# Row turns of a transformer block moved from TensorE to DMA transposes on SyncE's queue

**Trace summary.** One profiled execution on the slowest core, in us unless ns is written; L12 is line 12 of the kernel. 1 busy time (PEld: TensorE's weight loads), 2 busy tenths in 40 slices (PEclk: granted clock), 3 DMA queues, 4 the chain that ended last, 5 costly groups with the idle time before them and its releaser, 6 DMA issues.

```text
span 493.0 us, 12042 instructions; the slowest of 8 cores (488.2 to 493.0 us)
## 1 busy us (share of the span) xinstructions
PE 433.7 (88%) x4410; PEld 294.9 (60%) x4410; DVE 413.7 (84%) x898; ACT 323.2 (66%) x950; POOL 307.5 (62%) x285
## 2 busy tenths in 40 slices
PE   0286787689989999999999999999999999989776
PEld 0254474467755886478755885688568855645332
DVE  5578779999998889597877999999999888989661
ACT  0485179878964696457945797579757975787411
POOL 5236414547884677364981788478847882866881
PEclk9998698888888888888888999999999999989998
DMA  7792412330223021310224022601230223000201
GB/s 219 240 175 77 96 43 60 71 86 2 60 55 103 2 49 44 116 52 1 66 55 140 1 47 47 164 4 41 57 123 1 49 56 113 1 3 1 86 22 64
DMA packets 23290, 33.20 MB, mean 67 GB/s; under 512 B 7296, under 2 KB 8320, under 8 KB 23232
## 3 DMA queue, kind: packets, MB, share of 16 engines
q1 hardware_dynamic: 21024, 32.26, 24.3%
q10 hardware_dynamic: 2208, 0.17, 0.3%
HBM read 15.64 MB, written 4.19 MB: 40 GB/s over the span
## 4 chain that ended last, share of the span: by engine, by line
PE 51%; DVE 16%; POOL 12%; issue 8%; SPq 7%; ACT 4%; DMA 1%; DVEq 0%; POOLq 0%; ACTq 0%
PE wide L506 32%; PE ps_loc L552 5%; PE ps_pt L537 4%; PE ps_prev L520 3%; DVE negm L1411 2%; PE wide L561 2%; DVE prob L1408 2%; POOL prob L1179 2%; POOL msum L1120 2%; PE ps_own L528 2%; POOL qk_s L1108 2%; SPq L423 2%; DVE prob_t L1426 2%; POOL stage L1123 2%; ACT prob L849 1%
## 5 line engine op out<-in xcount | busy, mean ns | idle before, releaser
L849 ACT ACTIVATE prob<-prob,ebias,scales 128x128 f32<-128x128 f32 x256 | 123.0, 489 | 11.0 <-DVE ebias L1413 10.8
L1179 POOL TENSOR_TENSOR prob<-prob,pinv 128x512 f32<-128x512 f32 x64 | 66.8, 1044 | 97.2 <-DVE pinv L1418 96.9
L506 PE MATMUL wide<-xT,wqk 128*128 128x256 f16 x768 | 96.4, 287 | 0.0
L506 PEld LDWEIGHTS wide<-xT,wqk 128*128 128x128 f16 x768 | 78.1, 103 | 14.0 <-DVE wqk L384 1.5
L843 ACT ACTIVATE prob<-ps_prev 128x512 f32<-128x512 f32 x60 | 35.6, 593 | 68.1 <-PE ps_prev L523 67.8
L1108 POOL TENSOR_TENSOR qk_s<-qk_f,qk_s 128x512 f16<-128x512 f32 x32 | 39.5, 1233 | 38.0 <-DVE qk_s L1500 38.0
L1425 DVE TENSOR_TENSOR prob_t<-ps_pt,prev_t 128x512 f32<-128x512 f32 x64 | 42.9, 671 | 13.7 <-PE ps_pt L537 13.5
L1408 DVE COPY_PREDICATED prob<-own_mask,ps_own 128x512 f32<-128x512 int32 x64 | 46.7, 730 | 6.4 <-ACT prob L843 4.2
L506 PE MATMUL wide<-wv,xT 128*128 128x512 f16 x192 | 50.5, 420 | 0.0
L849 ACT ACTIVATION_READ_ACCUMULATOR prob<-prob,ebias,scales 128x1 f32 x256 | 50.2, 196 | 0.0
L506 PE MATMUL wide<-wffn,yT 128*128 128x512 f16 x192 | 48.7, 409 | 0.1
(11 more groups left out here) (235 smaller groups left out, 923.8 us busy)
## 6 DMA issues: line engine op xcount, KB each, us to landing
q_st<-qk_s SPq DMA_DIRECT2D x96, 64.0 KB, 2.0
k_st<-qk_s SPq DMA_DIRECT2D x96, 64.0 KB, 2.0
xin<-L_attn_x SPq DMA_DIRECT2D x8, 512.0 KB, 4.1
stage<-L_attn_x SPq DMA_DIRECT2D x8, 512.0 KB, 4.1
y<-stage SPq DMA_DIRECT2D x16, 256.0 KB, 2.3
stage<-L_attn_qkv_w SPq DMA_DIRECT2D x4, 512.0 KB, 11.4
vals<-L_attn_qkv_w SPq DMA_DIRECT2D x1, 1024.0 KB, 13.0
prob_t<-L_attn_rkv_w SPq DMA_DIRECT2D x1, 512.0 KB, 13.7
```

The source lines that it names most:

```text
L506: mm = pe.matmul(outp, lhs(a, k), rhs(b, k), start=(t == 0), stop=(t == len(terms) - 1))
L849: ins = act.activation(prob[:, slot(g, s), h, :], prob[:, slot(g, s), h, :], ACT.Exp, scale=s_exp, bias=ebias[:, s % 2, h:h + 1], accum_ou ...
L1179: pool.tensor_tensor(prob[:, slot(g, s)], prob[:, slot(g, s)], pinv[:, s % 2].unsqueeze(2).to_broadcast([P, HQ, P]), ALU.mult).then_inc(no ...
```

**Old kernel.**

- time, median of 3 runs: 480.48 us (lowest 479.3)
- span of the profiled execution, slowest core: 493.0 us (spans of the 8 cores 488.2 to 493.0 us)
- mean granted TensorE clock, slowest core: 0.907
- TensorE busy: 433.7 us, 88% of the span
- VectorE busy: 413.7 us, 84%
- ScalarE busy: 323.2 us, 66%
- GpSimd busy: 307.5 us, 62%
- SyncE's queue (q1): 32.26 MB, 24.3% of 16 engines

**Reference program.**

```python
def _L0_attn_ref(x, ...):
    qkv = x @ qkv_w + qkv_b
    q, k, v = jnp.split(qkv, 3, axis=-1)
    local = _local_attention(heads(q), heads(k), heads(v))     # window of 128, 16 heads of 32
    pooled = x.reshape(B, nlat, chunk, D).mean(axis=2)         # 64 chunks
    rq = (x @ rq_w + rq_b).reshape(...)                        # latent attention, 4 heads of 32
    rkv = pooled @ rkv_w + rkv_b
    ...
    remote = lat_out @ rout_w + rout_b
    gate = jax.nn.sigmoid(local @ gl_w + remote_h @ gr_w)
    mixed = gate * local + (1.0 - gate) * remote_h
    return mixed @ out_w + out_b
def _L0_ffn_ref(x, kernel, bias, a, b):
    w = simulate_quantize_int4(kernel)
    return x @ w + bias + (x @ a) @ b
x = x + _L0_attn_ref(_layernorm(x), ...)
x = x + _L0_ffn_ref(_layernorm(x), ...)
```

**Patch.** The rows of x from group 1 on and all second-normalised rows are turned by `dma_start_transpose` from `xs` and `ys` straight into `xT` and `yT`, on SyncE's queue, with a semaphore for each of the two tiles. Only group 0 of x is still turned by TensorE and copied by ScalarE. The uses of PSUM banks by the turns leave the rotation, save the first. On SyncE's queue the order within a body becomes: x turns, load of rows, load of residual, y turns, stacking of q, first store, stacking of k, second store; before, both stackings came ahead of both stores. VectorE waits for the transposes where it waited for TensorE before it overwrites `xs` and `ys`. In `last` the y turns go from TensorE's and ScalarE's orders to SyncE's, each pair ahead of its stores.

```diff
 RING = [("xt", 0, 1), ("xt", 1, 1), ("pool", 0, 1), ("v", 0, 0),
         ("ls", 0, 0), ("vt", 0, 0), ("qk", 0, 1), ("kv", 0, 1),
         ("rem", 0, -1), ("rem", 1, -1), ("qk", 1, 1),
-        ("yt", 0, -2), ("yt", 1, -2), ("qk", 2, 1), ("gate", 0, -1), ("gate", 1, -1),
+        ("qk", 2, 1), ("gate", 0, -1), ("gate", 1, -1),
         ("qk", 3, 1), ("rep", 0, -1), ("rep", 1, -1),
         ("v", 1, 0), ("ffn", 0, -2), ("lt", 0, 0),
         ("rq", 0, 1), ("lo", 0, 0), ("ffn", 1, -2),
         ("out", 0, -1), ("out", 1, -1)]
 
...
+        x_turned = [sem(f"x_turned{j}") for j in range(GT_TILES)]
+        y_turned = [sem(f"y_turned{j}") for j in range(GT_TILES)]
...
-                     if 0 <= g + of < NG and (kind, g) != ("kv", -1)]
+                     if 0 <= g + of < NG and (kind, g) != ("kv", -1) and (kind != "xt" or g == -1)]
...
 
             after(dve, pool_mm, g)
             for j in range(GT_TILES):
+                after(dve, x_turned[j], 16 * (g - 1))
                 after(dve, xn1, GT_TILES * g + j + 1)
                 dve.tensor_copy(xs[:, j, 0, :], xin[:, j, :]).then_inc(xhi, 1)
 
...
                     after(sp, x2_done, GT_TILES * (g - 1))
                     sp.dma_start(xres, x_dram[g - 1]).then_inc(xres_loaded, 16)
 
+            def turn_x(g, j):
+
+                if g >= 0 and is_group(g + 1):
+                    after(sp, xlo, GT_TILES * (g + 1) + j + 1)
+                    after(sp, v_mm, GT_TILES * g)
+                    sp.dma_start_transpose(
+                        xT[:, 1 - g % 2, :, :, j * P:j * P + P].rearrange("p a k t -> p (a k) t"),
+                        xs[:, j].rearrange("p a d -> p (a d)")).then_inc(x_turned[j], 16)
+
+            def turn_y(g, j):
+
+                if is_group(g - 2):
+                    after(sp, ylo, GT_TILES * (g - 2) + j + 1)
+                    after(sp, ffn_mm, GT_TILES * (g - 2))
+                    sp.dma_start_transpose(
+                        yT[:, :, :, j * P:j * P + P].rearrange("p a k t -> p (a k) t"),
+                        ys[:, j].rearrange("p a d -> p (a d)")).then_inc(y_turned[j], 16)
+
             def stack(dst, parts, chunks, loaded, g):
 
                 for h in range(HQ):
...
                         sp.dma_start(dst[HD * row:HD * row + HD, (g + 1) % 2, h, :, :],
                                      qk_s[HD * h:HD * h + HD, part, chunks, :]).then_inc(loaded, 16)
 
-            def stack_qk(g):
+            def stack_q(g):
                 if is_group(g + 1):
 
                     after(sp, qk_lo, NC * (g + 1) + 2)
                     stack(q_st, (0, 0, 1), slice(0, NC), q_stacked, g)
+
+            def stack_k(g):
+                if is_group(g + 1):
 
                     after(sp, qk_lo, NC * (g + 1) + 4)
                     stack(k_st, (0, 1, 0), slice(NC, 2 * NC), k_stacked, g)
...
                     sp.dma_start(y_dram[g - 2, :, j, :], yout[:, j, :]).then_inc(y_stored, 16)
 
             def body(g, p):
-                load_rows(g), load_residual(g), stack_qk(g), store(g, 0), store(g, 1)
+                turn_x(g, 0), turn_x(g, 1), load_rows(g), load_residual(g), turn_y(g, 0), turn_y(g, 1)
+                stack_q(g), store(g, 0), stack_k(g), store(g, 1)
 
             def last(g):
 
-                load_residual(g), load_residual(g + 1), store(g, 0), store(g, 1)
+                load_residual(g), turn_y(g, 0), turn_y(g, 1), load_residual(g + 1), store(g, 0), store(g, 1)
                 for n in (1, 2):
-                    store(g + n, 0), store(g + n, 1)
+                    turn_y(g + n, 0), turn_y(g + n, 1), store(g + n, 0), store(g + n, 1)
 
             run(body, last)
 
...
 
             def turn_x(g, j):
 
-                if is_group(g + 1):
+                if g == -1:
                     after(pe, xlo, GT_TILES * (g + 1) + j + 1)
                     ring_free(pe, g, "xt", j)
                     turn_rows(g, xs, "xt", j)
...
             def pool_rows(g):
 
                 if is_group(g + 1):
+                    after(pe, xlo, GT_TILES * (g + 2))
                     ring_free(pe, g, "pool")
                     for j in range(GT_TILES):
                         for k in range(KC):
...
                 if is_group(g + 1):
                     if g == -1:
                         pe.wait_ge(low_done["qk", n], 1)
-                    after(pe, xtr_out, GT_TILES * (g + 2))
+                    if g == -1:
+                        after(pe, xtr_out, GT_TILES)
+                    else:
+                        for j in range(GT_TILES):
+                            after(pe, x_turned[j], 16 * (g + 1))
                     ring_free(pe, g, "qk", n)
                     dst = ring_bank(g, "qk", n)
                     for u in range(2):
...
                                lambda s, k: wout[:, s, k, :], KC)
                     ring_done(mm, "out")
 
-            def turn_y(g, j):
-
-                if is_group(g - 2):
-                    after(pe, ylo, GT_TILES * (g - 2) + j + 1)
-                    ring_free(pe, g, "yt", j)
-                    turn_rows(g, ys, "yt", j)
-
             def ffn(g, j):
 
                 if is_group(g - 2):
                     if g == 2:
                         for n in range(PARTS["ffn"]):
                             pe.wait_ge(low_done["ffn", n], 1)
-                    after(pe, ytr_out, GT_TILES * (g - 2) + j + 1)
+                    after(pe, y_turned[j], 16 * (g - 1))
                     ring_free(pe, g, "ffn", j)
                     mm = three(ring_bank(g, "ffn", j)[:], lambda s, k: yT[:, s, k, j * P:j * P + P],
                                lambda s, k: wffn[:, s, k, :], KC)
...
 
 
                 between = [
-                    lambda: (turn_x(g, 0), turn_x(g, 1), pool_rows(g), values(g, 0)),
+                    lambda: (pool_rows(g), values(g, 0)),
                     lambda: (latent_scores(g), latent_v_turn(g), qk(g, 0), latent_kv(g)),
                     lambda: (remote(g, 0), remote(g, 1), qk(g, 1)),
-                    lambda: (turn_y(g, 0), turn_y(g, 1), qk(g, 2), gates(g, 0), gates(g, 1)),
+                    lambda: (qk(g, 2), gates(g, 0), gates(g, 1)),
                     lambda: (qk(g, 3), gate_rows(g, 0), gate_rows(g, 1)),
                     lambda: (values(g, 1), ffn(g, 0), latent_turn(g)),
                     lambda: (rq(g), latent_out(g), ffn(g, 1)),
...
                                          bias=ebias[:, s % 2, h:h + 1], accum_out=psums[:, s % 2, h:h + 1])
                 ins.then_inc(exp_done, 1)
 
-            def x_turned(g, j):
+            def first_x_turned(g, j):
 
                 q = 1 - g % 2
-                if is_group(g + 1):
+                if g == -1:
                     after(act, xtr, GT_TILES * (g + 1) + j + 1)
-                    after(act, v_mm, GT_TILES * g)
                     act.activation(xT[:, q, :, :, j * P:j * P + P], ring_bank(g, "xt", j)[:].bitcast(F16).rearrange(
                         "p (a k t) -> p a k t", a=2, k=KC), ACT.Copy).then_inc(xtr_out, 1)
-
-            def y_turned(g, j):
-
-                if is_group(g - 2):
-                    after(act, ytr, GT_TILES * (g - 2) + j + 1)
-                    after(act, ffn_mm, GT_TILES * (g - 2))
-                    act.activation(yT[:, :, :, j * P:j * P + P], ring_bank(g, "yt", j)[:].bitcast(F16).rearrange(
-                        "p (a k t) -> p a k t", a=2, k=KC), ACT.Copy).then_inc(ytr_out, 1)
 
             def qk(g, n):
 
...
             def body(g, p):
 
                 q = 1 - p
-                early = [lambda: (x_turned(g, 0), x_turned(g, 1)),
+                early = [lambda: None,
                          lambda: None,
                          lambda: (remote(g, 0), remote(g, 1)),
-                         lambda: (local(g - 1, q, 1), y_turned(g, 0), y_turned(g, 1)),
+                         lambda: local(g - 1, q, 1),
                          lambda: (latent_exps(g, 0), latent_exps(g, 1)),
                          lambda: None,
                          lambda: latent_turned(g),
...
                     act.wait_ge(high_done["rout"], 1)
                     scale_in_place(act, "rout", 0)
                     return
-                if g == 0:
-                    x_turned(g, 0), x_turned(g, 1)
                 for s in range(STEPS):
                     take_prev(g, p, s)
-                    if g or s > 0:
-                        early[s]()
+                    early[s]()
                     prior = steps_of(g, p, s, 1)
                     if is_group(prior[0]):
                         exps(*prior)
...
                     dve.tensor_scalar(x2n[:, j, :], x2[:, j, :], meanvar[:, 1, j, 0:1], rstd[:, 1, j:j + 1], ALU.subtract,
                                       ALU.mult).then_inc(xn2, 1)
                     after(dve, xn2, n)
-                    after(dve, ytr, n - GT_TILES)
+                    after(dve, y_turned[j], 16 * (g - 2))
```

(35 more changed lines are left out.)

**Forecast.** The prediction took TensorE, without a gap in the steady groups, as the bound: 480.5 - 12.6 (turns removed) + 4 (the end) + 1 (later stacking of k), about 473 us, with a range of 463 to 508.

**Outcome.** Change in run time: +2.0%.

The changed kernel is slower: 490.48 us (median of 4 runs, 489.45 at the lowest), against the 480.48 us of the kernel before (median of 3). The ratio is 1.020, with a 95% interval of 1.017 to 1.023: a loss clear of noise, though the interval doesn't settle whether it is more or less than 2%. All comparisons here set executions, or single cores, at the upper granted clock (0.93 to 0.98 over the span) against each other, since in many executions some cores ran long stretches at a lower clock, which puts the plain medians of the kernel before at 493 to 495 us in the experiments and mixes the two clocks in the ratios 0.990 (changed kernel) and 0.968 (fewer blocks turned) measured there.

The account below looks back on a forecast made before the run.

Parts of the forecast that it names:

- The turns lie on the path, 12 x 1.05 = 12.6 us come off: Steady groups: TensorE has no gap, so removing x turns from seven groups and y turns from five saves about 12.6 us.
- The x turns have 11.7 us of room: SyncE's queue, second store of y to next xT projection: 11.7 us for two transposes, about 5.8 us each before TensorE stalls.
- The end: Last groups: exposed y turn, 1.03 us plus a copy, becomes issue and landing of 4 to 6 us; 3 to 4 lost.
- The transposes may be much slower than plain transfers: x turns at 8 us each stall TensorE 4.3 us in seven groups, about 503 us; slower by over 2%: chance 0.34.
- The later stacking of k: SyncE's queue: stacking of k waits for the first store, 2 to 3 us later, just inside its room; 1 us counted overall.

**Why the prediction was wrong.**

- **The main cause.** At full clock the change took no time off the steady groups, and it added some 5 us at each end. The first pair of x transposes stood behind 24 stacking transfers in SyncE's queue, and at the end two landings of 3.1 and 3.3 us came into the chain of waits. Moving only that first pair ahead of the stacking of k gave back 3.7 us; turning only the last three groups' y on TensorE again gave back 5.8; with both ends put back and the transposes kept in the middle the median core took 474.1 us, against 474.6 before the change and 485.4 after it.
- **"The turns lie on the path, 12 x 1.05 = 12.6 us come off": this step failed, and it turned the sign.** The chain of waits that it read was of a stretch at a granted clock of 0.81, where a group took 57.0 us and TensorE had no gap. For that clock it was right: where cores of the changed kernel ran at 0.81, a group took 54.9 us, 2.1 us less. The executions behind the 480 us have a mean granted clock of 0.95 to 0.97, and at full clock a group takes 48.9 us, TensorE is busy for 48.1 of them and VectorE for 46.4, and the chain goes through VectorE and GpSimd for half of the group, and for two thirds once the turns are gone. The kernel before with 140 of these matmuls left out, and nothing in their place, still took 48.9 us for a group; all in all it gained 1.7 us by the median core. Even the 1.05 us was the price at the low clock: at full clock the same 16 matmuls take 0.90. The page of the profile said so beforehand: its row of the clock stands at 8 in the stretch that was read, and the profiled span of 493.0 us was 13 us above the time being predicted. No execution of the kernel before was traced at full clock throughout, so this rests on its two groups at full clock, on the 140 matmuls left out, and on the kernel with both ends put back.
- **"The x turns have 11.7 us of room": this step failed in the first group, and its cost wasn't in the sum at all.** The prediction asked when SyncE's queue was free in a steady group and found 11.7 us of room. In the first group the queue has no store ahead of the turns but all the stacking of q and k, and the turns were issued at 60.31 us though the rows were ready at 53.9. The first scores then started at 69.53 and not 63.82 us. TensorE waited 5.02 us and then ran its next 24 matmuls at a granted clock of 0.70, in 4.17 us and not 2.78. The distance from the pooling matmuls of group 1 to those of group 2 grew from 49.9 to 54.8 us.
- **The end was seen, and sized too small.** The prediction gave 4 to 6 us for issue and landing of a transpose and 3 to 4 us as the net loss. The landing was shorter than that, 3.1 to 3.3 us, and the loss larger: 4.7 us from the last pooling to the end in the traces, 5.8 us by the median core. What was missing is a second landing in the chain, ahead of the feed-forward of the group before, and behind it a TensorE at half clock, 5.30 us for twelve matmuls that take 2.76 with the turns on it.
- **"The transposes may be much slower than plain transfers": that feared way did not happen.** They landed in 2.9 to 3.1 us, against 2.2 for a plain store of the same size, and the steady pair, issued from 254.21 us, was there nearly 5 us ahead of its reader at 263.15. The Trainium skill, page Advanced Engine Details and Errata, section X-Bar Transpose (TRN2), states that such transposes are as fast as regular DMAs. This trace does not quite agree, with 0.7 to 0.9 us more. The slower outcome came from elsewhere. That 490 us still lies within the 463 to 508 us of the prediction is luck: the upper part of that range was priced from slow transposes.
- **The later stacking of k cost nothing,** as forecast but for the 1 us counted. It was issued by 252.5 us, and the scores that read it started at 257.1.
- **The middle was not quite free.** With the turns gone TensorE waits 1.8 to 2.0 us for VectorE ahead of the second feed-forward projection of a group, not 0.6 to 0.9, and in some groups that projection then runs mostly at the lower clock, 4.44 us instead of 2.75, so the group takes 50.6 us. This came in 21 of 56 groups of the changed kernel (the last four steady ones of 14 cores), some 2.5 us for a core, in none of the 32 at full clock of the kernel before, and as often with the transposes kept in the middle alone, which still took no longer than the kernel before. That the longer wait brings it is read from these counts and not tested by itself; why it comes in some groups and not in others is open.

**What to carry to other kernels.**

Before a row is priced, its granted clock is compared with that of the timed executions: TensorE had no gap at 0.81 and the work taken off it was worth 2.1 us for a group there, while at full clock it was not the limit and the same work was worth nothing. A transfer that replaces work on an engine is placed once for each stage, the first and the last too, since the queue ahead of it and the slack behind it are others there. When a move loses at the ends and is neutral in the middle, undo the ends before judging the move. An engine off the limit that is given less to do waits longer, and where that wait is in front of matmuls on the path it can cost clock. The Trainium skill, page VectorE: DVE Perf Modes, section Rules for kernel authors, advises TensorE for a 128x128 transpose where a PSUM destination is acceptable. Both ends of this kernel agree with that (at the end a tile's turn stood with 0.98 us in the chain of waits, a landing with 3.26), and in the middle the choice made a difference of about 0.5 us.

**What the runs showed of the hardware.**

- A DMA transpose of 128 rows by 1024 float16 took 1.2 to 1.3 us of SyncE's issue in the median (2.5 us at most), against 0.36 us for a plain store of 256 KB, and the 30 of them raised the packets of the run from 23,290 to 54,968, those under 512 bytes from 7,296 to 38,976. Loads of x landed in 4.9 us, and 4.3 in a second execution, against 4.1 before; nothing in the steady groups was seen to wait for them.
- Less work for TensorE can cost clock. At the end, with 0.40 us of work in 3.1 us, its granted clock fell to 0.50 and the next twelve matmuls took 5.30 us; with the turn put back on TensorE, and no landing to wait for, they took 2.76. At the start 24 matmuls took 4.17 us behind a wait of 5.02 us, and 2.78 without it. In the steady groups a wait of 0.6 to 0.9 us was never followed by such a fall (32 cases), and one of 1.8 to 2.0 us in 21 of 56.
- At a granted clock of 0.81 a group of this kernel took 57.0 us with TensorE busy throughout, and 54.9 us with 32 of its matmuls moved off; at full clock both took 48.9 us.
